# Cross-attention of a two-layer kernel: key sums moved into later steps, first latent in halves, scores by step, FFN weights earlier

**Profile.** How to read it: one execution, slowest core, us unless ns; L and a number is a source line. 1 busy time by engine, 2 the same in 40 slices (tenths; PEclk the granted TensorE clock), 3 DMA queues, 4 the chain that set the end, 5 groups by cost and what they waited for, 6 DMA issues and landing times.

```text
span 601.3 us, 10876 instructions
## 1 busy us (share of the span) xinstructions
PE 540.7 (90%) x3537; PEld 413.1 (69%) x3566; DVE 446.7 (74%) x1055; ACT 304.2 (51%) x908; POOL 272.8 (45%) x359
## 2 busy tenths in 40 slices
PE   1899899969999998677998899999999998999996
PEld 1677678547878865355776787878787777875554
DVE  4899997895764547789878965998569787457764
ACT  2711313503333425356896776667884775435552
POOL 3768882265555507377447743684235232000000
PEclk9999998979999999788999999999999999999999
DMA  7992101917777652011001100114000000000011
GB/s 235 351 309 62 36 19 45 249 45 211 207 196 224 134 141 71 0 35 36 2 11 37 27 0 2 37 36 141 1 1 2 1 1 2 2 1 18 28 36 61
DMA packets 40206, 45.85 MB, mean 76 GB/s; under 512 B 11470, under 2 KB 33304, under 8 KB 40152
## 3 DMA queue, kind: packets, MB, share of 16 engines
q1 hardware_dynamic: 29176, 28.11, 15.4%
q0 software_dynamic: 3792, 10.36, 7.2%
q10 hardware_dynamic: 7184, 6.69, 3.3%
HBM read 32.67 MB, written 12.48 MB: 75 GB/s over the span
## 4 chain that ended last, share of the span: by engine, by line
PE 68%; DVE 14%; ACT 5%; issue 4%; DMA 4%; POOL 3%; DVEq 0%; POOLq 0%; ACTq 0%
PE PS L898 8%; PE PS L795 7%; PE PS L869 7%; PE PS L652 6%; PE PS L974 5%; PE PS L889 4%; PE PS L878 3%; PE PS L811 3%; PE PS L856 3%; PE PS L988 3%; PE PS L854 3%; DMA AR<-YG,slotB 2%; PE PS L671 2%; DVE AR L1377 2%; ACT WE L576 2%
## 5 line engine op out<-in xcount | busy, mean ns | idle before, releaser
L576 ACT ACTIVATE WE<-PS,R 128x128 f32<-128x128 f32 x256 | 90.1, 378 | 69.8 <-DVE R L1573 69.8
L1197 POOL TENSOR_TENSOR WE<-WE 64x512 f32<-64x512 f32 x32 | 50.0, 1561 | 107.3 <-PE PS L869 81.0
L869 PE MATMUL PS<-AR,WE 128*128 128x128 f32 x512 | 69.4, 280 | 5.7 <-ACT WE L576 2.0
L869 PEld LDWEIGHTS PS<-AR,WE 128*128 128x128 f32 x512 | 69.6, 197 | 3.6 <-issue 1.3
L652 PE MATMUL PS<-AR 128*128 128x336 f32 (+1 forms) x192 | 52.7, 427 | 17.5 <-DMA AR<-Z 12.9
L1161 POOL DMA_INDIRECT XN<-Xn,tok x47 | 44.8, 953 | 36.9 <-PE PS L780 31.3
L652 PEld LDWEIGHTS PS<-AR 128*128 128x128 f32 x192 | 36.9, 199 | 29.4 <-issue 20.1
L576 ACT ACTIVATION_READ_ACCUMULATOR WE<-PS,R 128x1 f32 x256 | 55.4, 217 | 0.0
L1112 POOL TENSOR_TENSOR AR<-CT 128x224 f32<-128x224 f32 (+6 forms) x105 | 47.4, 490 | 12.2 <-PE PS L652 12.2
L795 PE MATMUL PS<-WE,XN 128*128 x188 | 50.1, 389 | 2.3 <-issue 1.0
L440 ACT ACTIVATE XN<-X,shift,rstd 128x256 f32<-128x256 f32 x31 | 17.2, 594 | 57.1 <-POOL shift L1100 57.1
(11 more groups left out here) (205 smaller groups left out, 1216.1 us busy)
## 6 DMA issues: line engine op xcount, KB each, us to landing
YG<-XN ACTq DMA_DIRECT2D x47, 128.0 KB, 3.4
X<-in_x SPq DMA_DIRECT2D x4, 512.0 KB, 6.1
AR<-Z SPq DMA_DIRECT2D x4, 512.0 KB, 9.2
WE<-in_Wd SPq DMA_DIRECT2D x1, 2048.0 KB, 13.6
Xn<-XN SPq DMA_DIRECT2D x16, 128.0 KB, 1.7
AR<-in_Wo SPq DMA_DIRECT2D x1, 2048.0 KB, 10.1
Xm<-X SPq DMA_DIRECT2D x32, 64.0 KB
X<-Xm SPq DMA_DIRECT2D x8, 256.0 KB, 3.8
```

The costliest lines, as they stand in the source:

```text
L576: ins = nc.scalar.activation(P[:, u % 2, i, :], bank(a)[:, b * 128:(b + 1) * 128], ACT.Exp, bias=nm[:, u % 2, i:i + 1], accum_out=rs[:, u ...
L869: ins = mm(bank(a)[:, b * 128:(b + 1) * 128], Q[:, u % 2, a, b * 128:(b + 1) * 128], keys[:, 4 * g + b, :], start=False, stop=(b == 3))
L1197: tt(Q[64:128, u % 2, 0, :], ra[64:128, u % 2, :], rbm[64:128, u % 2, :], ALU.add).then_inc(s.q_r, 1)
```

**Timings so far.**

- time, median of 3: 602.74 us (602.7 to 604.72)
- profiled execution: its own time, its span: 603.08 us, 601.3 us
- TensorE matmul busy: 540.7 us, 90% of the span
- VectorE, ScalarE, GpSimd busy: 446.7, 304.2, 272.8 us
- chain that ended last: TensorE, VectorE, ScalarE: 68%, 14%, 5% of the span
- first and last softmax exponential: start at 257.3 and 508.8 us

**Computes.**

```python
def _L1_xattn_ref(q, kv, seg_id, ...):          # B, Lq, Lk = 2, 512, 128 in name; here 16 x 128
    kv_c = kv @ W_kvc                            # KVC = 64
    q_c = q @ W_dq                               # QC = 96
    q_nope = (q_c @ W_uq)...; q_rope = (q_c @ W_qr)...     # 16 heads, R = 64
    k_nope = (kv_c @ W_uk)...; v = (kv_c @ W_uv)...; k_rope = kv_c @ W_kr
    q_rope = _rope(q_rope, lq); k_rope = _rope(k_rope, lk)
    scores = (q_nope . k_nope + q_rope . k_rope) * scale
    scores = where(k in [seg - 8, seg], scores, -1e30)
    return (softmax(scores) @ v).reshape(b, lq, H * HD) @ W_o

def ternary_quant(w):
    s = mean(abs(w)); return clip(round(w / s), -1, 1) * s
# _L1_ffn_ref: (silu(x @ w1q.T) * (x @ w3q.T)) @ w2q.T
```

**Modification.**

- Steps 0 to 9 compute the scores as two products over 64 rows (latent part, then rope part), with the two heads in the upper and lower half of the rows, alternating; the rope weights come a second time with their heads exchanged (`WRS`), so that one copy and one sum each cover 128 partitions. Both maxima then wait for both heads.
- The sums of steps 0 and 1 are on VectorE, all others stay on GpSimd.
- The keys' second half sums and second turn move from ahead of the steps to steps 6 and 13 to 15; the second turn reads an SBUF copy.
- The first latent is computed and copied in two halves, and the transposes of the keys lie between them. The gathers of batches 4 to 7 are issued ahead of the steps, and `LN_EPS` of the first four rows is added on VectorE.
- The projection and the rotation of step 1 come behind the scores of step 0.
- The FFN's weights are loaded after the first combines, their sums are in steps 8 to 10, the scale in step 11, the ternary forms in steps 13 to 15 and 20 to 22.

```diff
+FFN_ABS = 8
+FFN_SCALE = 11
+TERNARY = (13, 14, 15, 20, 21, 22)
+HALVES = 10
+SUMS_DVE = (0, 1)
...
             sp.wait_ge(s.y_blk, NB)
+            for a in range(2):
+                sp.dma_start(WRS[:, :, a, :], Wqr[:, :, 1 - a, :]).then_inc(s.qr_w, 16)
             sp.dma_start(WRA, Wqr).then_inc(s.qr_w, 16)
-            sp.wait_ge(s.res2, B)
+            sp.wait_ge(s.cw_ready, 4)
+            sp.wait_ge(s.res2, B // 4)
...
+                if u < HALVES:
+                    nc.scalar.activation(Q[:, u % 2, 0, :], bank(2), ACT.Copy).then_inc(s.q_n, 1)
+                    return
...
+            def scores_in_halves(u):
+                g = u // 8
+                for a in range(2):
+                    if u >= 1:
+                        pe.wait_ge(s.exp_done, 2 * u - 1 + a)
+                    mm(bank(a), identb, maskb[:, 4 * g:4 * g + 4, :].rearrange("p b k -> p (b k)"), start=True, stop=False)
+                pe.wait_ge(s.q_n, u + 1)
+                for part in range(2):
+                    if part == 1:
+                        pe.wait_ge(*rope_sums(u, 0))
+                    for b in range(4):
+                        for a in range(2):
+                            lo = 64 * a
+                            ins = mm(bank(a)[:, b * 128:(b + 1) * 128], Q[lo:lo + 64, u % 2, part, b * 128:(b + 1) * 128],
+                                     (K01, K10)[a ^ part][lo:lo + 64, 4 * g + b, :], start=False, stop=(part == 1 and b == 3))
+                            if part == 1 and b == 3:
+                                ins.then_inc(s.s_ready, 1)
...
             pe.wait_ge(s.ab_sb, 2)
-            pe.wait_ge(s.kt_sb, 2)
-            for c in range(3):
+            for c in range(2):
                 latent(0, c)
-            pe.wait_ge(s.qr_w, 16)
+            pe.wait_ge(s.qr_w, 3 * 16)
+            pe.wait_ge(s.qc_left, 1)
             project(0)
-            project(1)
...
             for b in range(4):
-                rsqrt(b, 1, s.ln3_stats, b + 1, s.rstd3)
+                rsqrt(b, 1, s.ln3_stats, b + 1, s.rstd3, added=True)
+            for b in range(4, 8):
+                gather(b)
+            def rope_sum(u):
+                pool.wait_ge(s.rope_mul, u + 1)
+                if u == 2:
+                    for b in range(4, 8):
+                        pool.wait_ge(gat[b % 4], 32 * 2)
...
+                if u < HALVES:
+                    tt(Q[:, u % 2, 1, :], ra[:, u % 2, :], rbm[:, u % 2, :], ALU.add).then_inc(s.q_r, 1)
+                    pool.wait_ge(*rope_sums(u, 0))
+                    return
...
-            keys_turn(0)
-            combine(0)
-            keys_add(0, 0)
-            combine(1)
-            keys_add(0, 1)
-            combine(2)
-            combine(3)
-            for b in range(4):
-                row(b)
-            keys_turn(1)
-            keys_add(1, 0)
-            keys_add(1, 1)
+            for b in range(3):
+                combine(b)
+            row(0)
+            row(1)
+            combine(3)
+            row(2)
+            row(3)
+            keys_turn(0)
+            keys_add(0, 0)
             rope(0)
-            rope(1)
...
-                        dve.wait_ge(s.s_ready, 2 * u + a + 1)
+                        dve.wait_ge(s.s_ready, 2 * u + 2 if u < HALVES else 2 * u + a + 1)
...
+                if u == 0:
+                    rope(1)
+                    probs_scaled(0)
+                if u == 6:
+                    keys_add(0, 1)
+                if u == 13:
+                    keys_turn(1)
+                if u in (14, 15):
+                    keys_add(1, u - 14)
```

More of the change, by code:

```diff
@@ L23 @@
 FFN_ROWS = (26, 27)
-FFN_SCALE = 24
+FFN_ABS = 8
+FFN_SCALE = 11
+TERNARY = (13, 14, 15, 20, 21, 22)
 DVE_SUM = 256
@@ L79, in flamingo_kernel @@
         WN = sb("WN", [QC, H // 2, 2, KVC])
-        WRA = WE[0:QC, 9216:10240].rearrange("p (m a c) -> p m a c", m=H // 2, a=2)
+        WRA, WRS = (WE[0:QC, lo:lo + 1024].rearrange("p (m a c) -> p m a c", m=H // 2, a=2) for lo in (9216, 10240))
         R2 = sb("R2", [128, 1536])
@@ L178, in flamingo_kernel @@
                for j in range(2)] for i in range(2)]
-        wtmp = RT[:, 0:1536]
+        wtmp = WE[:, 10240:11776]
         rs = R2[:, 0:16].rearrange("p (u i) -> p u i", u=2)
@@ L182, in flamingo_kernel @@
         ri = R2[:, 48:64].rearrange("p (u i) -> p u i", u=2)
+        kr1 = WE[:, 8192:8704]
         PSt = ctx.enter_context(nc.psum_tensor("PS", [128, 8, 512], f32))
@@ L312, in flamingo_kernel @@
         s.q_r = sem("q_r")
+        s.q_rd = sem("q_rd")
         s.p_norm = sem("p_norm")
@@ L321, in flamingo_kernel @@
         s.kr_sb = sem("kr_sb")
+        s.kr1_sb = sem("kr1_sb")
+        s.qc_first = sem("qc_first")
+        s.qc_left = sem("qc_left")
         s.scale_sb = sem("scale_sb")
@@ L344, in flamingo_kernel, with rope_sums @@
         yg_out = [s.yg0, s.yg1, s.yg2, s.yg3]
+        def rope_sums(u, a):
+            on_dve = u in SUMS_DVE
+            earlier = [v for v in range(u) if (v in SUMS_DVE) == on_dve]
+            count = sum(1 if v < HALVES else 2 for v in earlier)
+            return (s.q_rd if on_dve else s.q_r), count + (1 if u < HALVES else a + 1)
         block = ctx.enter_context(nc.Block())
@@ L523, in latent @@
                                          ACT.Copy).then_inc(s.xn3_T, 1)
+                    if g == 0:
+                        act.wait_ge(s.qc_ready if c else s.qc_first, 1)
+                        nc.scalar.activation(qc[0][:, 256 * c:256 * c + 256], bank(2 + c)[0:QC, 0:256],
+                                             ACT.Copy).then_inc(s.qc_sb if c else s.qc_left, 1)
                 else:
                     act.wait_ge(s.qc_ready, g + 1)
-                    nc.scalar.activation(qc[g % 2], bank(4 if g else 6)[0:QC, :], ACT.Copy).then_inc(s.qc_sb, 1)
+                    nc.scalar.activation(qc[g % 2], bank(4)[0:QC, :], ACT.Copy).then_inc(s.qc_sb, 1)
             def q_nope(u):
@@ L538, in _ @@
             nc.scalar.activation(Wkrs[:, :], Wkrs[:, :], ACT.Copy, scale=SCALE).then_inc(s.kr_w, 1)
+            act.wait_ge(s.slots, 1)
+            nc.scalar.activation(expsum[:, :], second[:, :], ACT.Exp)
             for c in range(4):
@@ L544, in _ @@
             for c in range(2):
+                if c:
+                    act.wait_ge(s.kr_ready, 2)
+                    nc.scalar.activation(kr1, bank(1), ACT.Copy).then_inc(s.kr1_sb, 1)
                 act.wait_ge(s.ab_ready, c + 1)
@@ L551, in _ @@
                                      ACT.Copy).then_inc(s.cw_sb, 1)
+            latent(0, 0)
             for c in range(2):
@@ L561, in split_rows @@
                                      bank(t if g else 4).rearrange("p (k n) -> p k n", k=DK), ACT.Copy).then_inc(s.split_hi, 1)
-            for c in range(3):
-                latent(0, c)
+            latent(0, 1)
             q_nope(0)
-            q_nope(1)
             for u in range(34):
@@ L578, in _ @@
                         ins.then_inc(s.exp_done, 1)
+                if u == 0:
+                    q_nope(1)
                 if u + 2 < 32:
@@ L595, in _ @@
                     split_rows(0, FFN_ROWS.index(u))
-                if 21 <= u < 24:
-                    i, w = u - 21, (w1f, w3f, w2f)[u - 21]
+                if FFN_ABS <= u < FFN_ABS + 3:
+                    i, w = u - FFN_ABS, (w1f, w3f, w2f)[u - FFN_ABS]
                     act.wait_ge(s.w_ffn, 64)
@@ L833, in latent @@
                     ins.then_inc(s.xn3_xp, 1)
-                elif g == 0:
-                    for n in range(2):
-                        pe.wait_ge(s.xn3_T, n + 1)
+                    if g == 0:
+                        if c == 0:
+                            keys_transposed()
+                        pe.wait_ge(s.xn3_T, c + 1)
                         for k in range(DK):
-                            ins = mm(bank(6)[0:QC, n * 256:(n + 1) * 256], Wdqs[:, k, :], xbT[:, k, n * 256:(n + 1) * 256],
+                            ins = mm(bank(2 + c)[0:QC, 0:256], Wdqs[:, k, :], xbT[:, k, c * 256:(c + 1) * 256],
                                      start=(k == 0), stop=(k == DK - 1))
-                    ins.then_inc(s.qc_ready, 1)
+                        ins.then_inc(s.qc_ready if c else s.qc_first, 1)
                 else:
@@ L855, in project @@
                     pe.wait_ge(s.rope_read, u)
-                mm(bank(3), WRA[:, m, :, :].rearrange("p a c -> p (a c)"), qc[g % 2], start=True, stop=True).then_inc(s.proj, 1)
+                mm(bank(3), (WRS if u < HALVES else WRA)[:, m, :, :].rearrange("p a c -> p (a c)"), qc[g % 2], start=True, stop=True).then_inc(s.proj, 1)
                 if u == 0:
                     mm(bank(2), WN[:, m, :, :].rearrange("p a c -> p (a c)"), qc[g % 2], start=True, stop=True).then_inc(s.proj_n, 1)
+            def scores_in_halves(u):
[15 more added lines that the diff above has]
+                                ins.then_inc(s.s_ready, 1)
             def scores(u):
                 g = u // 8
```

(104 more changed lines are left out.)

**Estimate beforehand.** VectorE and the chain of sum, scores and maximum were taken to bound steps 0 to 4, TensorE from step 5 on. Savings of 5, 5 and 2 us sum to 12 us, giving 591 us, range 584 to 601.

**After the run.** Change in run time: -1.6%.

| | before | after |
|---|---|---|
| time, median | 603.73 us (602.7 to 605.52, 4 runs) | 593.83 us (593.39 to 596.71, 4 runs) |
| span of the profiled execution | 601.3 us | 591.5 us |
| TensorE matmul busy in it | 540.7 us | 543.8 us |

The ratio is 0.9839, 95% interval 0.9807 to 0.987: the time is 1.6% lower, 9.9 us. TensorE works no less than before; it waits less.

A forecast was written before the change was run, and what follows sets the result against it.

The forecast's parts named there:

- Ahead of the first step: Stretch before step 0: moving late key adds and their turn off VectorE brings the first exponential about 5 us earlier.
- Steps 0 to 4: First attention steps: one whole sum, one ScalarE copy and gathers issued ahead save some 1.2 us a step, about 5 us.
- From step 5 on TensorE bounds, and the shorter sums give nothing: Attention steps from 5 on: TensorE is the bound, so shorter sums save nothing there.
- The weights, 2 us: Late steps: taking the FFN weights' work out of them, where TensorE idles 2.1 of 20 us, saves 2 us.
- In the middle it lies in VectorE's slack: Middle steps: the moved weights' work fits into VectorE's idle time there.
- The strongest way to the other side: Ten steps with halved scores: half-height products do not overlap, 2.2 us more TensorE each, about 612 us; slower given 0.08.

**Why the prediction was right.**

The forecast was 591 us (584 to 601), by three terms: 5 us ahead of the first step, 5 us in steps 0 to 4, 2 us for the FFN weights. Measured were 593.83 us, 9.9 us less than before at a ratio of 0.9839. The direction and the places at the start were right; two of its statements on what lies behind step 4 failed.

**The main cause** is that in the kernel before TensorE, though the busiest engine, waited for the others at the start of the attention, and that the change takes work from those: from VectorE ahead of step 0, from GpSimd and VectorE in the first ten steps. By the transposes of the probabilities, the kernel after is 6.3 us ahead in step 0 and 11.1 us ahead in step 2. Undoing the three main parts brings the time back to that of before (604.13 us, ratio 1.0007). By the traces, from the first key product to the end: with the scores in halves undone from step 2 on, and so two GpSimd sums in place of one, that stretch was 5.0 us longer; with the late key sums and turn put back ahead of step 0, 3.3 us; with the FFN weights put back in the late steps, 2.2 us, of which 2.05 us lie in one late step, left longer than it was before (10.54 us in place of 8.49), since the thresholds of the ternary form stayed where the change had put them. No one part is the whole; keys and weights meet on VectorE in the middle, and undone together they cost 6.9 us, more than 3.3 + 2.2.

- **Ahead of the first step, 5 us forecast.** The first exponential came 7.84 us sooner. With the late key sums and turn alone put back it came 5.95 us later again, so the mechanism was right and the term too small at that point. It was too large at the end: of the 7.0 us that put-back keys delay the early steps, 3.7 us are returned in steps 14 to 17, and 3.3 us remain. The forecast did not charge the moved key work to the steps that it moved to.
- **Steps 0 to 4, some 1.2 us a step.** From the exponentials of step 1 to those of step 4 the steps took 6.5, 6.6 and 6.4 us in place of 8.0, 8.6 and 8.4. Step 0 became longer, 10.2 us in place of 8.9, since the projection of step 1 now lies in it (9.4 us in a second trace of the kernel after, at a granted clock of 1.00 in place of 0.83). The forecast named VectorE and the chain of sum, scores and maximum as the bound; from 252.7 to 267.0 us the chain of the kernel before lies on GpSimd's sums and on the gathers that it issues behind them. Both of the sources named, shorter sums and gathers ahead, take part. With whole scores from step 2 on, the second product of a combine took 1,373 ns (median) in place of 486, and TensorE stood idle 1.93 us and then ran at a granted clock of 0.82 to 0.90. With all three main parts undone and the gathers still ahead, the step to the second transposes took 8.43 us against 11.11 before; steps 0 and 1 kept their one sum on VectorE there, so the share of the gathers is open.
- **"From step 5 on TensorE bounds, and the shorter sums give nothing" failed.** It holds in steps 5 to 7, where halves even cost TensorE: a step takes 6.33 us (from 294.87 to 301.20) in place of 5.94, some 0.4 us more. But steps 8 and 9 have combines and gathers again; there halves gain 3.8 us, which whole scores from step 2 on lost between steps 7 and 10. With two sums the chain ran over GpSimd there: two sums, and then a wait of 3.50 us for a gathered row. The rule had to be by what a step does, not by its number.
- **The weights, 2 us.** The late steps gain 3.6 us, but the middle pays about as much: as against the order of the kernel before, the move is worth some 0.2 us (an estimate, 2.2 less 2.05). "In the middle it lies in VectorE's slack" failed: the kernel before has such slack (VectorE works 27.3 of the 40 us from 340 to 380 us), and the change put the late key work into the same steps. After it VectorE works 38.2 of those 40 us and TensorE 36.2; with keys and weights both put back it is 27.7 and 40.0.
- **The strongest way to the other side**, that products in different halves of the rows do not overlap, did not come: 32 half-height instructions take 2.06 us, 16 whole ones 2.20. The Trainium skill, "TensorE: Matmul & The Clock Gate", Part 3, says that matmuls in different row groups of the array run at the same time; this trace agrees.

At the transposes of step 4 the kernel after is 10.4 us ahead, close to the 10 us of the first two terms. That the end stands at 9.9, near the sum of 12, is in part luck: steps 9 to 11 gained 2.6 us that the forecast put at nothing, and the middle lost 5.3 us between steps 11 and 17 that it put at nothing too.

**What to carry to other kernels.**

Work moved off the critical path lands in steps that must have room for it one by one: put the busy time of the engine in exactly those steps beside it, with everything else that moves there. The engine with the lowest busy share (GpSimd here) can still hold the chain in a few steps, by what it issues only behind its own work, and can hold up a neighbour: look at the chain step by step, and at how long a neighbour's same instruction takes with and without it. Choose between two forms of a step by what bounds that step, as the halves, which cost TensorE 0.4 us a step where it bounds and gain several us where sums, gathers and combines do. And when a part is put back to see what it is worth, compare the run with the kernel before as well, step by step: it can put back the work and not the order.

**What the runs showed of the hardware.**

- A VectorE product with two SBUF inputs, 486 ns by itself, took about 1,373 ns beside a GpSimd sum of 64 x 512. It goes the other way too: two GpSimd sums of the kernel after (at 352.93 and 361.88 us) took 2.33 us in place of 1.26, where VectorE's scaling of the probabilities, 1.23 us long, had begun 0.02 us ahead of them.
- A GpSimd sum took 1.26 us on 64 partitions x 512 (at 252.71 us before) and 1.26 us on 128 x 512 (at 259.12 us after), so one whole sum costs half of two half-height ones.
- A TensorE idle of 1.93 us, up to 271.59 us, went with a mean granted clock of 0.82 from 274 to 280 us, though TensorE was busy throughout that stretch. The two groups of score instructions alone took 1.47 + 1.91 us in place of 2 x 1.05, 1.3 us more.
- The granted clock in one place differs between two executions of the same kernel: 0.83 and 1.00 from 250 to 260 us, with 3.19 and 2.06 us for the same 32 products.
- The start of the first key product varied from 221.3 to 225.8 us over the traces, more than any single part of the change is worth by itself except the halves. From a common event on, and behind step 3, the steps of two traces of one kernel agree to 0.03 us. Differences of parts were to be read only from a common event.
